# A two-layer vision tower on one core: the second mixture of experts moved from one-hot products to rows in DRAM

## The chip, the cores and the metric

The kernel runs on one core of a Trainium2 chip. Its metric is device time in microseconds (us), median of several runs. The core has TensorE (PE in the views; PEld is its weight load), VectorE (DVE), ScalarE (ACT), GpSimd (POOL) and SyncE (SP), each with its own instruction stream, which wait for one another by semaphores, and DMA queues that move data between DRAM and the on-chip memory. TensorE's clock has two levels, 1.2 and 2.4 GHz; the views print what was granted as a share of the higher one (0.50 and 1.00).

## What is computed

32 images give 544 tokens of D = 128 features. Layer 0 is a retention block and a mixture of 2 shared and 8 routed experts (the "first mixture"). Layer 1 is attention with mixed heads and a mixture of 32 experts, two of them for each token (the "second mixture"). The change lies in the second mixture, which the reference gives so (C is 43 here, N = 32, K = 2):

```python
probs = softmax(x_flat @ Wg)
vals, idx = top_k(probs, K); vals = vals / clip(vals.sum(-1), 1e-9)
a = idx.reshape(BTK); oh = one_hot(a, N)
rank = cumsum(oh, axis=0) - oh                 # place of a pair within its expert
pos = take_along_axis(rank, a[:, None], 1)[:, 0]
keep = pos < C                                 # at most C = 43 rows for an expert
dest = where(keep, a * C + pos, N * C)
buf = zeros((N * C, D)).at[dest].set(x_flat[token], mode='drop').reshape(N, C, D)
h = relu(einsum('ncd,ndh->nch', buf, W1) + b1[:, None, :])
o = (einsum('nch,nhd->ncd', h, W2) + b2[:, None, :]).reshape(N * C, D)
w = vals.reshape(BTK) * keep
y = segment_sum(o[minimum(dest, N * C - 1)] * w[:, None], token)
y = where(segment_sum(w, token) <= 1e-12, x_flat, y)
```

Before it x_flat is a layernorm of the token (mean and variance over D), and y is added to the token's residual h.

## The kernel before, in words

Tokens lie in G = 5 groups of 119 (the last has 68) on the partitions. An order written out by hand sets the program of each engine: every engine has its own block of code, and semaphores (`wait_ge`, `then_inc`) tie them. What follows names the stages in order of time.

**Layer 0.** Patches, retention, then the first mixture. Its router finds for each group the two experts (max, max_index), marks them, and TensorE counts places with products against `ones` and `before`. POOL then scatters the tokens' rows into DRAM (`rooms`) with ten indirect DMAs (L530), two for each group. SP waits for all of them and loads dense blocks of 128 rows (`xb`, L445). Each block is turned by TensorE (L1550), copied by DVE (`xbT`, L1026), run through up and down products with a 128 by 128 weight block (`w_ring`, loaded 8 ahead by SP), biased by DVE (`o_sb`, L1043) and scattered back to DRAM by row number with an indirect DMA of POOL (`o_rows`, L537). SP waits for all 16, loads the two result rows of each token (`o_tok`, L459), and DVE joins them to h (L1068, L1074). While the rows travel, TensorE works on the shared experts (`w_s`).

**Layer 1's attention** is a loop of iterations i over groups, skewed: in one iteration TensorE has `mix` of group i, `turn_probs` and `mix2` of i-1, `turn_attn` and `attend` of i-2, `project` of i-3. ACT has the exponential of i, and the copies `pT`, `attnT` (L728) and `aoT` (L734). DVE has the softmax, masks and the join of h (L1147), and from there the layernorm of the group, in which POOL takes the power -0.5 (L505).

**The second mixture's router** stands behind the loop: when all five groups are normed and their logits lie in bank 7, DVE works on all of them at once (L1173 to L1197): softmax, max, max_index, marks, places after TensorE's counts, slots and weights. Filler products of 512 columns (`fill(22, 2)`) stand between the logits and the counts on TensorE.

**The second mixture's experts** run in four quarters q of 8 experts with 44 slots. No row goes through DRAM: DVE builds one-hot matrices `disp` (119 by 352) from the slots, and TensorE gathers tokens with them as products (`gather`, once for the high and once for the low part of each number, 352 columns each), spreads the slots back (`spread`, `back`), runs the experts (`moe_up` 132 columns, `moe_down`), and combines (`combine`, 272 columns, high and low). At the end yT is copied (L772), turned back (L1866), joined (`ymoe`, L1296) and stored by SP (L469).

**SP's queue** loads inputs in a fixed order. `zeros` are written to `rooms` early, the first 8 `w_ring` loads follow the small inputs, and the second mixture's weights `m1`, `m2` are loaded when layernorm 2 is done.

Of the kernel before, what the change touches and what calls it, by code (L numbers as in the profile page):

```python
# [52 lines left out]
SLOTS = CAP + CAP % 2  # L53
CHUNK = 8
QS = EM // CHUNK
CW = CHUNK * SLOTS
ROOM = 64
PAIR = 2 * ROOM
FAR = 64
# [3 lines left out]
RSQRT_SEED = 0x5F3759DF  # L63
# [12 lines left out]
def build(nc, dram, out):  # L76
    with ExitStack() as ctx:
# [47 lines left out]
        slot_row = sb("slot_row", [GT, SLOTS])  # L125
        slot_col = sb("slot_col", [PAIR, 1])
        pair_sel = sb("pair_sel", [EM, EM // 2, PAIR], BF16)
        own_row = sb("own_row", [2 * CHUNK, CHUNK])
        ones_r = sb("ones_r", [2 * CHUNK, 128], F32R)
        moe_b1 = sb("moe_b1", [128, EM])  # L130
        moe_b2 = sb("moe_b2", [EM, D])
# [8 lines left out]
        probs = sb("probs", [GT, G, EM])  # L140
        picked = sb("picked", [GT, G, EM], BF16)
        second = sb("second", [GT, G, EM])
        top8 = sb("top8", [GT, G, 8])
        top_i = sb("top_i", [GT, G, 8], U32)
        top_f = sb("top_f", [GT, G, 8])
        r_max = sb("r_max", [GT, G])
        r_sum = sb("r_sum", [GT, G])
        weight = sb("weight", [GT, G, EM])
# [16 lines left out]
        pair_w = sb("pair_w", [GT, G, 2])  # L165
        fallback = sb("fallback", [GT, G])
        kept = sb("kept", [GT, G])
        mix_w = sb("mix_w", [GT, H, H, S])
# [8 lines left out]
        slots = sb("slots", [GT, G, EM])  # L177
# [6 lines left out]
        slotT = sb("slotT", [EM, T], BF16)  # L184
        x_hi = sb("x_hi", [GT, G, D], F32R)
        x_lo = sb("x_lo", [GT, G, D], F32R)
        buf = sb("buf", [128, 2, CW + 2 * SLOTS])
        pre = sb("pre", [128, CW])
        wrow = sb("wrow", [2 * CHUNK, 2, CW], F32R)
        back = sb("back", [PAIR, 8, T], F32R)  # L190
        yT = sb("yT", [128, T])
        w_hl = sb("w_hl", [GT, G * QS, 2 * CHUNK], F32R)
        weightT = sb("weightT", [EM, T])
# [38 lines left out]
        m1 = sb("m1", [128, EM, D])  # L232
        m2 = sb("m2", [128, EM, D])
        with ExitStack() as attention1:
# [6 lines left out]
        disp = sb("disp", [GT, 2, G, CW], F32R)  # L241
        mhid = sb("mhid", [128, QS, CHUNK, ROOM])
        o_hi = sb("o_hi", [PAIR, QS, 4 * D], F32R)
        o_lo = sb("o_lo", [PAIR, QS, 4 * D], F32R)

# [5 lines left out]
                 "slot_row", "slot_col", "pair_sel", "own_row", "m1", "m2"]  # L251
        together = (("m1", "m2"), ("w_ret_out", "centre_w", "gate_w", "gate_b", "iota", "route_c", "b1_cols", "sb2_all", "pair_ids", "spare_row"),
                    ("b2_all", "w_qkv", "w_out", "th1", "th2", "sel_m", "b_qk", "b_v", "b_out", "block", "block_scaled",
                     "router_w", "moe_b1", "moe_b2", "slot_row", "slot_col", "own_row"),
                    ("pair_sel", "before", "ones", "room_base"),
# [44 lines left out]
        shifted = sem("shifted")  # L300
        exp_ready = sem("exp_ready")
        weight_ready = sem("weight_ready")
        w_turned = sem("w_turned")
        wT_ready = sem("wT_ready")
# [50 lines left out]
        picked_ready = sem("picked_ready")  # L355
        rank_done = sem("rank_done")
        slots_ready = sem("slots_ready")
        gaps_zero = sem("gaps_zero")
        x_split = sem("x_split")
        w_split = sem("w_split")  # L360
        onehot_ready = sem("onehot_ready")
        gather_done = sem("gather_done")
        buf_ready = sem("buf_ready")
        wrow_done = sem("wrow_done")
        wrow_ready = sem("wrow_ready")
        wcast_done = sem("wcast_done")
        mup_done = sem("mup_done")
        relu_ready = sem("relu_ready")
        mhid_ready = sem("mhid_ready")
        mdown_done = sem("mdown_done")  # L370
        mout_hi = sem("mout_hi")
        mout_lo = sem("mout_lo")
        spread_done = sem("spread_done")
        back_ready = sem("back_ready")
        combined = sem("combined")
        yT_ready = sem("yT_ready")
        y_turned = sem("y_turned")
# [3 lines left out]
        rooms = nc.dram_tensor("rooms", (ROOMS, RW), F32).ap()  # L381
        o_rows = nc.dram_tensor("o_rows", (SPARE + 2 * T, D), F32).ap()
# [4 lines left out]
        blk = ctx.enter_context(nc.Block())  # L387

# [9 lines left out]
        def _(sp):  # L398
# [66 lines left out]


# [7 lines left out]
        def _(pool):  # L474
# [6 lines left out]
            nc.gpsimd.memset(probs[:], 0.0)  # L481
            nc.gpsimd.memset(slots[:], 0.0)
            nc.gpsimd.memset(second[:], 0.0)
            nc.gpsimd.memset(ones_r[:].bitcast(F32), 1.0)
# [25 lines left out]
            load("pair_sel", pair_sel[:], dram["pair_sel"])  # L510
# [54 lines left out]
            rstd(3)  # L565

            pool.wait_ge(xn_ready, 4 * G)
            nc.gpsimd.memset(buf[:, :, CW:], 0.0)
            nc.gpsimd.memset(mhid[:], 0.0).then_inc(gaps_zero, 1)
            pool.wait_ge(x_split, 1)  # L570
            nc.gpsimd.tensor_tensor(x_lo[:], xn[:], x_hi[:].bitcast(F32), ALU.subtract).then_inc(x_split, 1)
# [3 lines left out]
        def _(act):  # L575
# [55 lines left out]
            def deviation(g):  # L631

                act.wait_ge(aggr_ready, G + g + 1)
                nc.scalar.activation(ln_std[:, g:g + 1], mv[:, g, 1:2], ACT.Sqrt, bias=eps_col[:, 0:1]).then_inc(std_ready, 1)

            def second_copy(g):

                act.wait_ge(xn_ready, G + g + 1)
                act.wait_ge(ids_ready, 1)
                nc.scalar.copy(xm[0:rows(g), g, 1, 0:D], xm[0:rows(g), g, 0, 0:D]).then_inc(xm_ready, 1)  # L640
# [71 lines left out]
            for i in range(G + 2):  # L712
# [6 lines left out]
                if i < G:  # L719
                    n = rows(i)  # L720
                    act.wait_ge(mix_read, i + 1)
                    nc.scalar.activation(sm_e[0:n, i % 2], sm_e[0:n, i % 2], ACT.Exp).then_inc(sme_ready, 1)
                if 0 <= i - 2 < G:
                    g = i - 2
                    n = rows(g)
                    for p in range(2):
# [3 lines left out]
                                       ).then_inc(attnT_ready, 1)  # L730
                if 0 <= i - 2 < G:
# [6 lines left out]
            turn_out(3)  # L738
            nc.scalar.copy(x_hi[:], xn[:]).then_inc(x_split, 1)
            act.wait_ge(shifted, 1)  # L740
            nc.scalar.activation(probs[:], probs[:], ACT.Exp).then_inc(exp_ready, 1)

            for g in range(G):
                act.wait_ge(w_turned, g + 1)
                nc.scalar.copy(slotT[:, cols(g)], ps[0:EM, 3 + g % 4, 0:rows(g)]).then_inc(wT_ready, 1)

            def gathered(q):
                act.wait_ge(gather_done, q + 1)
                nc.scalar.copy(buf[:, q % 2, 0:CW], ps[:, 0, 0:CW]).then_inc(buf_ready, 1)

            gathered(0)
            for g in range(G):
                act.wait_ge(w_turned, G + g + 1)
                nc.scalar.copy(weightT[0:EM, cols(g)], ps[0:EM, 3 + g % 4, 0:rows(g)]).then_inc(wT_ready, 1)
# [21 lines left out]
        def _(dve):  # L776
# [424 lines left out]
            def onehots(q, g):  # L1201

                if q >= QS:
                    return
# [771 lines left out]
```

## Time and profile before

| | us |
|---|---|
| median of three runs | 238.38 (236.65, 238.38, 241.2) |
| the profiled execution | 237.75 |
| its span | 235.9 |
| PE busy | 211.2 (90%) |
| DVE busy | 119.1 (51%) |
| ACT busy | 79.7 (34%) |
| POOL busy | 52.6 (22%) |
| mean granted clock | 0.949 |

The span is what the trace covers; the profiled execution's own time is 1.85 us longer. All times within the trace count from the span's start. The stages stand there as follows: first mixture's scatter 56 to 70, its experts 75 to 107, attention 125 to 172, the second router 172 to 189, the second mixture's quarters 189 to 231, then the end.

### The profile page before, as it was taken

The numbers are of one execution on the slowest core, as the hardware profiler recorded it, in microseconds if no ns is written. First come the engines' busy times: TensorE is split into PE (matmuls) and PEld (weight loads), VectorE is DVE, ScalarE is ACT, GpSimd is POOL, SyncE is SP. The second block draws the span as 40 slices with busy tenths as digits, with TensorE's granted clock in tenths as the row PEclk, the third lists the DMA queues.
The fourth block names the chain that finished last, engine by engine and source line by source line (L and its number), as shares of the span: only waits on it lengthen the run. The fifth ranks groups of instructions, "written<-read, shape, count | busy, mean of one in ns | idle before, by whom it ended". The sixth has DMA issues, their size and how long they took to land.

```text
span 235.9 us, 4407 instructions
## 1 busy us (share of the span) xinstructions
PE 211.2 (90%) x1612; PEld 165.3 (70%) x1615; DVE 119.1 (51%) x415; ACT 79.7 (34%) x231; POOL 52.6 (22%) x86
## 2 busy tenths in 40 slices
PE   6999999988997899999679697998786999999982
PEld 2975667877775899999646577997653676776661
DVE  0034376886341222220771266666349668674942
ACT  2002355452448666650017412334320241321301
POOL 8007043003783254443120000000151000000000
PEclk9997999985569999999999999999999799999999
DMA  6969988930113299511229600000000000000001
GB/s 204 274 147 359 322 316 252 386 132 12 46 41 96 64 304 361 196 38 42 83 53 400 260 3 0 4 0 3 0 0 0 3 0 0 4 0 0 3 0 47
DMA packets 14711, 26.29 MB, mean 111 GB/s; under 512 B 4486, under 2 KB 9014, under 8 KB 14434
## 3 DMA queue, kind: packets, MB, share of 16 engines
q1 hardware_dynamic: 13010, 24.07, 29.9%
q0 software_dynamic: 1680, 1.94, 3.4%
q8 instruction: 13, 0.21, 0.4%
q14 instruction: 8, 0.07, 0.1%
HBM read 21.38 MB, written 4.81 MB: 111 GB/s over the span
## 4 chain that ended last, share of the span: by engine, by line
PE 76%; DVE 10%; ACT 6%; DMA 4%; issue 2%; POOL 0%; DVEq 0%; SPq 0%
PE ps L1303 72%; DMA patchesT<-in_patchesT 2%; DMA o_tok<-o_rows 1%; PE ps L1313 1%; PE ps L1677 1%; ACT attnT L728 1%; DVE dots_m L1110 1%; DMA o_rows<-o_sb,result_row 1%; ACT hid_b L703 1%; DVE h L1068 1%; DVE bn L787 1%; PE ps L1550 1%; ACT L697 1%; ACT L696 1%; ACT aoT L734 0%
## 5 line engine op out<-in xcount | busy, mean ns | idle before, releaser
L505 POOL TENSOR_TENSOR ln_rstd<-ln_var,minus_half 119x1 f32<-119x1 f32 x15 | 8.3, 557 | 71.2 <-DVE ln_var L795 71.0
L703 ACT ACTIVATE hid_b<-ps,w_ring 128x128 f32<-128x128 f32 x64 | 18.1, 365 | 10.9 <-PE ps L1303 10.9
L1241 DVE TENSOR_SCALAR back<-ps,slot_col 128x272 fp32r<-128x272 f32 x32 | 15.7, 497 | 10.9 <-PE ps L1303 10.8
L537 POOL DMA_INDIRECT o_rows<-o_sb,result_row x16 | 15.5, 970 | 20.5 <-DVE o_sb L1043 20.5
L580 ACT COPY xT<-ps 128x119 f32<-128x119 f32 (+1 forms) x20 | 4.9, 250 | 44.9 <-PE ps L1313 38.4
L1303 PE MATMUL ps<-w_ring,hid_b 128*128 128x128 f32 x128 | 17.1, 277 | 1.2 <-ACT hid_b L703 1.2
L1303 PE MATMUL ps<-xbT,w_ring 128*128 128x128 f32 x128 | 16.8, 275 | 0.0
L1303 PEld LDWEIGHTS ps<-w_ring,hid_b 128*128 128x128 f32 x128 | 15.5, 192 | 1.7 <-ACT hid_b L703 1.7
L1043 DVE TENSOR_TENSOR o_sb<-ps,b_all 128x128 f32<-128x128 f32 x16 | 4.7, 292 | 23.2 <-PE ps L1303 23.2
L1303 PE MATMUL ps<-filler 128*128 128x512 bf16 x45 | 14.3, 450 | 1.7 <-DVE filler L843 1.5
L1303 PEld LDWEIGHTS ps<-xbT,w_ring 128*128 128x128 f32 x128 | 15.5, 192 | 0.0
L530 POOL DMA_INDIRECT rooms<-xm,room x10 | 10.9, 1089 | 17.9 <-issue 17.9
L875 DVE TENSOR_TENSOR sd<-ps,decay 119x476 f32<-119x476 f32 (+1 forms) x20 | 10.8, 602 | 3.1 <-PE ps L1303 2.9
L1303 PE MATMUL ps<-mix_w,dots_m 119*119 119x136 f32 (+1 forms) x80 | 10.4, 283 | 1.2 <-DVE dots_m L1110 1.2
L1303 PE MATMUL ps<-xT,w_s 128*128 128x272 f32 x32 | 11.5, 527 | 0.0
L1303 PE MATMUL ps<-patch_w,patchesT 128*119 128x128 f32 (+1 forms) x60 | 10.6, 344 | 0.8 <-DMA patchesT<-in_patchesT 0.8
L1303 PEld LDWEIGHTS ps<-mix_w,dots_m 119*119 119x119 f32 (+1 forms) x80 | 9.5, 174 | 2.4 <-DVE dots_m L1110 1.4
L1303 PEld LDWEIGHTS ps<-patch_w,patchesT 128*119 128x119 f32 (+1 forms) x60 | 9.6, 233 | 2.2 <-issue 1.7
L1303 PE MATMUL ps<-w_s,hid_s 128*119 128x128 f32 (+1 forms) x80 | 9.2, 274 | 1.7 <-DVE h L1032 1.7
L1110 DVE TENSOR_TENSOR dots_m<-ps,block_scaled 119x476 f32<-119x476 f32 (+1 forms) x10 | 5.6, 605 | 9.7 <-PE ps L1303 9.7
L1303 PEld LDWEIGHTS ps<-w_s,hid_s 128*119 128x119 f32 (+1 forms) x80 | 8.8, 174 | 1.9 <-DVE h L1032 1.9
L1208 DVE TENSOR_TENSOR disp<-slots,slot_row 119x352 fp32r<-119x352 f32 (+1 forms) x20 | 9.7, 512 | 0.0
(242 smaller groups left out, 427.1 us busy)
## 6 DMA issues: line engine op xcount, KB each, us to landing
w_ring<-in_w_routed SPq DMA_DIRECT2D x16, 514.0 KB, 5.5
m<-in_m SPq DMA_DIRECT2D x2, 2048.0 KB, 10.1
rooms<-zeros SPq DMA_DIRECT2D x8, 330.0 KB, 6.3
patchesT<-in_patchesT SPq DMA_DIRECT2D x6, 272.0 KB, 5.7
xb<-rooms SPq DMA_DIRECT2D x16, 66.0 KB, 2.0
w_s<-in_w_s SPq DMA_DIRECT2D x2, 512.0 KB, 6.9
w_qkv<-in_w_qkv SPq DMA_DIRECT2D x1, 768.0 KB
b_all<-in_b_all SPq DMA_DIRECT2D x1, 512.0 KB
```

The costliest lines, as they stand in the source:

```text
L505: nc.gpsimd.tensor_tensor(ln_rstd[:, g:g + 1], ln_var[:, g:g + 1], minus_half[:], ALU.pow).then_inc(rstd_ready, 1)
L530: nc.gpsimd.indirect_dma_start(rooms[:], bass.IndirectOffsetOnAxis(ap=room[0:n, g, k:k + 1], axis=0), xm[0:n, g, k, :], None).then_inc(sca ...
L537: nc.gpsimd.indirect_dma_start(o_rows[:], bass.IndirectOffsetOnAxis(ap=result_row[:, b:b + 1], axis=0), o_sb[:, b, :], None).then_inc(o_sc ...
L580: nc.scalar.copy(xT[:, cols(g)], ps[:, TURN_BANK[layer] + g % 2, 0:rows(g)]).then_inc(xT_ready, 1)
L696: nc.scalar.activation(top_e[:], top_e[:], ACT.Exp).then_inc(top_exp, 1)
L703: nc.scalar.activation(hid_b[:, b % RING, c, :], ps[:, b % 2, c * BS:(c + 1) * BS], ACT.Gelu, bias=w_ring[:, b % WRING, FF + c:FF + c + 1] ...
L875: nc.vector.tensor_tensor(sd[0:n, g % 2, r, :, :, 0:n], src, decay[0:n, r, :, 0:n].unsqueeze(2).to_broadcast([n, 2, 2, n]), ALU.mult).then ...
L1043: nc.vector.tensor_tensor(o_sb[:, b, :], ps[:, 4 + b % 2, 0:D], bias, ALU.add).then_inc(block_out, 1)
L1110: nc.vector.tensor_tensor(dots_m[0:n, g % 2, p, :, 0:n], src, block_scaled[0:n, 0:n].unsqueeze(1).to_broadcast([n, 4, n]), ALU.mult).then_ ...
L1208: nc.vector.tensor_tensor(disp[0:m, q % 2, g].rearrange("p (e c) -> p e c", e=CHUNK), slots[0:m, g, q * CHUNK:(q + 1) * CHUNK].unsqueeze(2 ...
L1241: nc.vector.tensor_scalar(halves(back[:, (u // 2) % 8, :])[:, u % 2], ps[0:PAIR, 4 + u % 2, 0:HALF], slot_col[:, 0:1], None, ALU.is_equal) ...
L1303: return nc.tensor.matmul(out_, lhsT, rhs, start=first, stop=last)
```

## The change

The second mixture now takes the way of the first. Slots are 32 x 43 = 1376 dense rows.

- **Router by group.** It moves into the attention loop, which gets 2G (DVE, ACT) or 2G + 1 (PE) iterations. For group g: ACT `deviation` (square root) and DVE `root_inverse`, `normalised` in iteration g + 4 in place of POOL's power; TensorE `router_turn`, `router_logits` and DVE `pick2`, `mark2` in iteration g + 5; TensorE `slot_ranks` and DVE `place2` in g + 6. ACT loads the square root's table by a `warm` at the loop's iteration 4. Softmax is taken on the two largest logits alone, after the loop (`gap`, `pair_w2`).
- **Rows by DRAM.** POOL's `scatter2` sends each group's rows with two indirect DMAs to `rooms2`. SP waits for all ten and loads blocks `xb2` in three pieces. SP zeroes `rooms2` once, 0.73 MB, after the small inputs and ahead of the `w_ring` loads; it replaces three small loads there (and POOL loses `pair_sel`).
- **Experts.** 11 blocks of 128 slots are turned, 8 chunks of 4 experts have plain fp32 up and down products of 43 columns for each expert; ACT rectifies (4 for a chunk), DVE adds the bias, TensorE turns the results, ACT copies them, and POOL scatters them with 11 indirect DMAs to `o_rows` by the number that travelled with the row.
- **End.** SP waits for the 11, loads `o2_tok` (5 loads), DVE joins (`first_pair`, `ymoe`), SP stores.
- The one-hots, their high and low parts and the four quarters are gone. `fill(22, 2)` becomes `fill(12, 6)`, behind the last counts. `m1`, `m2` lie elsewhere in memory and are loaded under the same condition.

The diff, cut to its core:

```diff
 # SP
-            for name, tile in (("slot_row", slot_row), ("slot_col", slot_col),
-                               ("own_row", own_row)):
-                load(name, tile[:], dram[name])
+            sp.dma_start(rooms2[0:SLOTS, :].rearrange("(p a r) d -> p a (r d)", p=SLOTS // 16, a=4),
+                         zeros[0:SLOTS // 16, 0:4 * RW].unsqueeze(1).to_broadcast([SLOTS // 16, 4, 4 * RW])
+                         ).then_inc(rooms2_zero, 16)
...
+            sp.wait_ge(scattered2, 16 * 2 * G)
+            for p, (first, past_) in enumerate(PIECES):
+                whole = min(past_, SLOTS // BS)
+                sp.dma_start(xb2[:, first:whole, :], rooms2[first * BS:whole * BS, :].rearrange(
+                    "(b p) d -> p b d", p=BS)).then_inc(x2_loaded[p], 16)
...
+            sp.wait_ge(o2_scattered, 16 * NT)
+            for g in range(G):
+                sp.dma_start(o2_tok[0:rows(g), g, :, :], picked_rows[g * GT:g * GT + rows(g)]).then_inc(o2_loaded[g], 16)
 # ACT, attention loop
-            for i in range(G + 2):
+            for i in range(2 * G):
...
+                if i == G - 1:
+                    nc.scalar.activation(warm[:], eps_col[0:1, 0:1], ACT.Sqrt)
...
+                if 0 <= i - 4 < G:
+                    deviation(i - 4, 3)
+                if 0 <= i - 5 < G:
+                    g = i - 5
+                    act.wait_ge(xn_turned, 3 * G + g + 1)
+                    nc.scalar.copy(xT[:, cols(g)], ps[:, 0, 0:rows(g)]).then_inc(xT_ready, 1)
+                    second_copy(g, 3)
 # POOL
+            def scatter2(g):
+                n = rows(g)
+                pool.wait_ge(slot_ready, g + 1)
+                pool.wait_ge(xm_ready, G + g + 1)
+                for k in range(2):
+                    nc.gpsimd.indirect_dma_start(
+                        rooms2[:], bass.IndirectOffsetOnAxis(ap=slot[0:n, g, k:k + 1], axis=0),
+                        xm[0:n, g, k, :], None).then_inc(scattered2, 16)
...
 # PE
+            def slot_ranks(g):
+                n = rows(g)
+                pe.wait_ge(marks2_ready, g + 1)
+                for f in range(g):
+                    mm(ps[0:n, 1 + g % 2, 0:EM], ones[:, 0:n], either2[:, f, :], f == 0, False)
+                mm(ps[0:n, 1 + g % 2, 0:EM], before[0:n, 0:n], either2[0:n, g, :], g == 0, True).then_inc(rank2_done, 1)
...
+            here(pe, "m1", "m2")
+            fill(12, 6)
...
+            def slots_up(c):
+                pe.wait_ge(x2T_ready, turned_for(c))
+                if c >= 2:
+                    pe.wait_ge(hid2_ready, PER * (c - 1))
+                for k in range(PER):
+                    e = c * PER + k
+                    last = mm(ps[:, 2 + c % 2, k * CAP:(k + 1) * CAP], m1[:, e, :], x2T[:, e * CAP:(e + 1) * CAP])
+                last.then_inc(up2_done, 1)
...
+            for c in range(CHUNKS):
+                if c + 1 < CHUNKS:
+                    for b in range(turned_for(c), turned_for(c + 1)):
+                        slots_turned(b)
+                    slots_up(c + 1)
+                slots_down(c)
+                if c >= 1:
+                    results_turned(c - 1)
+            results_turned(CHUNKS - 1)
```

Three places show how the order moves. First, ACT in iterations 4 and 5 of the attention loop, with the change:

```order
L737 ACTIVATE sm_e<-sm_e 68x136 [waits mix_read]
L739 ACT_TABLE_LOAD
L739 ACTIVATE warm<-eps_col 1x1
L745 COPY attnT<-ps 119x476 [waits attn_turned] x2
L649 ACTIVATE ln_std<-mv,eps_col 119x1 [waits aggr_ready]
L758 COPY aoT<-ps 128x476 [waits pv_done]
L731 COPY pT<-ps 68x2x68 [waits p_turned]
```

Before, the copies `attnT`, `aoT` and `pT` followed the exponential with nothing between them; now a table load stands ahead of `attnT`, and the deviation between `attnT` and `aoT`.

Second, DVE's round for one group after the attention's own work has run out, with the change:

```order
L807 BN_AGGR mv<-bn 119x2 [waits stats_ready]
L1124 TENSOR_TENSOR place_of<-marks,ps 119x64 [waits rank2_done]
L1126 TENSOR_REDUCE slot_rank<-place_of 119x2 [waits dve_step]
L1127 TENSOR_TENSOR own_slot<-slot_rank,first_slot 119x2 [waits dve_step]
L1128 SCALAR_TENSOR_TENSOR spare_slot<-slot_rank,pair_ids 119x2
L1130 TENSOR_TENSOR slot<-own_slot,spare_slot 119x2 [waits dve_step]
L894 RECIPROCAL ln_rstd<-ln_std 119x1 [waits std_ready]
L900 TENSOR_SCALAR xm<-h,mv,ln_rstd 119x128 [waits var_ready]
L1104 MAX top<-ps 119x8 [waits logits_done]
L1105 MAX_INDEX top_i<-top,ps 119x8 [waits dve_step]
L1112 TENSOR_TENSOR marks<-iota,top_i 119x64 [waits picks_ready]
L1117 TENSOR_TENSOR either<-marks 119x32 [waits pick_marked]
```

Such a round runs once for each group, where before one pass over all groups did the router. (The row of `first_slot`, which nothing on TensorE waits for, is left out.)

Third, TensorE in the experts: a quarter before (`moe_up` with `spread` and the next gather), and two chunks of the change behind it.

```order
L1303 MATMUL ps<-buf,m 128x132 [waits relu_ready,gaps_zero,buf_ready]
L1303 MATMUL ps<-buf,m 128x132 x3
L1303 MATMUL ps<-slotT,pair_sel 128x272 [waits back_ready]
L1303 MATMUL ps<-buf,m 128x132 x4
L1303 MATMUL ps<-wrow,ones_r 128x352 [waits wrow_ready]
L1303 MATMUL ps<-slotT,pair_sel 128x272 [waits back_ready]
L1303 MATMUL ps<-disp,x_hi 128x352 [waits onehot_ready,buf_ready]
L1303 MATMUL ps<-disp,x_hi 128x352 [waits onehot_ready] x4
```

```order
L1724 MATMUL ps<-ident,xb2 128x128 [waits x2T_ready] x2
L1263 MATMUL ps<-x2T,m1 128x43 [waits hid2_ready,x2T_ready]
L1263 MATMUL ps<-x2T,m1 128x43 x3
L1263 MATMUL ps<-hid2,m2 128x43 [waits hid2_ready]
L1263 MATMUL ps<-hid2,m2 128x43 x3
L1753 MATMUL ps<-ident,o2T 128x128 [waits o2T_ready]
```

Products of 132 to 352 columns give place to products of 43 columns, and each chunk's first product waits for a block that TensorE has just turned and DVE has copied.

## Rows read from the trace of the kernel before

**Rows 1.** The page's costliest groups: instruction, count, busy us, mean ns of one, idle before.

```profile
L1303 PE MATMUL ps<-filler 128*128 128x512 bf16 x45 | 14.3, 450 | 1.7 <-DVE filler L843 1.5
```

**Rows 2.** Chain of waits, 186 to the end: start us, us, what.

```profile
189.13 31.47 PE ps L1303 x213
...
232.54 0.51 DVE ymoe L1296 x2
```

**Rows 3.** Chain of waits, 150 to 190.

```profile
171.99 0.30 DVE h L1147
...
182.18 0.19 DVE slots L1193
```

**Rows 4.** ACT's timeline in iteration 4 of attention: start us, us, instruction, idle before.

```profile
158.55 0.32 ACT L722 ACTIVATE sm_e<-sm_e 68x136 f32<-68x136 f32 x1
159.39 1.01 ACT L728 COPY attnT<-ps 119x476 f32<-119x476 f32 x2 [0.52 <-PE ps L1677]
```

**Rows 5.** Chain of waits, 54 to 78: first router, and a table load.

```profile
55.50 0.24 DVE top_i L924 x2
...
56.52 0.20 DVE first L932
...
56.81 0.18 DVE either L936
...
57.13 2.09 PE ps L1303 x11
...
74.06 1.28 ACT L696
```

**Rows 6.** POOL's timeline, end of the first mixture's scatter.

```profile
68.98 1.09 POOL L530 DMA_INDIRECT rooms<-xm,room  x1 [0.30 <-issue]
```

**Rows 7.** Timeline behind that scatter: load, first turns, first copy.

```profile
71.79 3.66 SPq L445 DMA_DIRECT2D xb<-rooms  x8
...
74.10 0.44 PE L1550 MATMUL ps<-ident,xb 128*128 128x128 f32 x2 [0.81 <-ACT hid_s L693]
74.57 0.29 DVE L1026 COPY xbT<-ps 128x128 f32<-128x128 f32 x1 [6.98 <-PE ps L1550]
```

**Rows 8.** Busy time by stretch: PE, PEld, DVE, ACT, POOL, granted clock, DMA share, GB/s.

```profile
48.00:52.00 4.00, 3.13 (x25) 2.68 (x24) 3.50 (x19) 1.75 (x9) 0.00 (x0) 0.96 0.29 113
52.00:64.00 12.00, 11.24 (x56) 9.09 (x54) 6.24 (x39) 4.75 (x15) 6.04 (x6) 0.50 0.11 25
...
69.00:71.00 2.00, 2.00 (x10) 1.36 (x8) 0.00 (x0) 1.43 (x2) 1.98 (x2) 1.00 0.14 29
79.00:106.00 27.00, 26.66 (x240) 26.47 (x239) 8.19 (x44) 16.07 (x57) 13.59 (x14) 1.00 0.63 209
...
180.00:183.00 3.00, 1.48 (x19) 1.11 (x19) 2.72 (x13) 0.28 (x2) 0.00 (x0) 1.00 0.00 0
...
185.00:188.00 3.00, 3.00 (x11) 2.25 (x12) 1.15 (x3) 0.45 (x1) 0.00 (x0) 0.50 0.00 0
```

**Rows 9.** TensorE's timeline, 64 to 71: the shared experts' products behind the first router.

```profile
63.96 7.35 PE L1303 MATMUL ps<-xT,w_s 128*128 128x272 f32 x20
```

**Rows 10.** Groups of TensorE's products in 52 to 64: instruction, count, busy us, mean ns.

```profile
L1303 PE MATMUL ps<-either,ones 119*119 119x8 bf16 x14 | 2.2, 247 | 0.0
```

**Rows 11.** Chain of waits, 100 to 116: end of the first mixture.

```profile
101.17 3.59 PE ps L1303 x32
...
107.28 0.30 DVE o_sb L1043
...
107.85 2.24 DMA o_rows<-o_sb,result_row
...
110.10 2.95 DMA o_tok<-o_rows
...
113.08 0.36 DVE h L1068
```

**Rows 12.** The page's DMA issues: names, count, KB each, us to landing.

```profile
rooms<-zeros SPq DMA_DIRECT2D x8, 330.0 KB, 6.3
```

More of the change, by code:

```diff
@@ L480, in _ @@
             nc.gpsimd.memset(sq[:, :, :, E16:E16 + 1], EPS)
[L481 to L484, printed above, removed]
+            nc.gpsimd.memset(slot_rank[:], 0.0)
             nc.gpsimd.memset(one[:], 1.0)
@@ new lines, in slots_out @@
+            def slots_out(b):
+                n = slots_of(b)
+                act.wait_ge(o2_turned, b + 1)
+                nc.scalar.copy(o2_sb[0:n, b, :], ps[0:n, 6 + b % 2, 0:D]).then_inc(o2_ready, 1)
+            rectified(0)
+            for c in range(CHUNKS):
+                if c + 1 < CHUNKS:
+                    rectified(c + 1)
+                if c >= 1:
+                    for b in range(whole_after(c - 2) if c >= 2 else 0, whole_after(c - 1)):
+                        slots_out(b)
@@ L775, in _ @@
+            for b in range(whole_after(CHUNKS - 2), NT):
+                slots_out(b)
         @blk.vector
@@ new lines, in slots_biased @@
+            def slots_biased(c):
+                dve.wait_ge(down2_done, c + 1)
+                own = slice(c * PER, (c + 1) * PER)
+                nc.vector.tensor_tensor(
+                    o2T[:, c * PER * CAP:(c + 1) * PER * CAP].rearrange("p (e s) -> p e s", e=PER),
+                    ps[:, 4 + c % 2, 0:PER * CAP].rearrange("p (e s) -> p e s", e=PER),
+                    moe_b2[:, own].unsqueeze(2).to_broadcast([128, PER, CAP]), ALU.add).then_inc(o2T_ready, 1)
+            for b in range(turned_for(0)):
+                slots_in(b)
@@ L1300, in _ @@
+            first_pair(0)
+            for g in range(G):
+                n = rows(g)
+                if g + 1 < G:
+                    first_pair(g + 1)
+                dve.wait_ge(first_paired, g + 1)
+                nc.vector.scalar_tensor_tensor(ymoe[0:n, g, :], o2_tok[0:n, g, 1, :], pair_w2[0:n, g, 1:2], h[0:n, g, :],
+                                               ALU.mult, ALU.add).then_inc(result_ready, 1)
         @blk.tensor
@@ L1722, in _ @@
                     mix2(i - 1)
+                if 0 <= i - 5 < G:
+                    router_logits(i - 5)
                 if 0 <= i - 2 < G:
                     attend(i - 2)
-            for g in range(3):
-                logits(3, g, 7, router_w)
-            turn_tokens(3, range(3, G), lambda g: logits(3, g, 7, router_w) if g >= 3 else None)
-            logits(3, G - 1, 7, router_w)
-            here(pe, "before", "ones", "moe_b2")
-            fill(22, 2)
-            pe.wait_ge(picked_ready, 1)
@@ L1735, in _ @@
-            for g in range(G):
-                n = rows(g)
-                for f in range(g):
-                    mm(ps[0:n, 5, g * EM:(g + 1) * EM], ones[:, 0:n], picked[:, f, :], f == 0, False)
-                last = mm(ps[0:n, 5, g * EM:(g + 1) * EM], before[0:n, 0:n], picked[0:n, g, :], g == 0, True)
-            last.then_inc(rank_done, 1)
-            turn(slots_ready, [1] * G, slots, w_turned, (wT_ready, 0), bank=3, banks=4)
-            here(pe, "m1", "m2", "pair_sel")
-            pe.wait_ge(x_split, 2)
```

608 lines of the change are left out of this document (222 added, 386 removed).

## The prediction, made before the changed kernel ran

> **What bounds the kernel now.** I read the profile from the end. The page gives PE 90% of the span, so the chain of waits is the next view. The reader is to see there that the last 47 us have two parts. From 189.13 on the chain is TensorE almost without a break [rows 2]: 31.47 us in one piece, then the last quarter's products, until the final join ends at 233.05 and the span at 235.9, 2.85 later. Before it, between the join of the last attention group at 171.99 and 189.13, the chain walks over DVE, POOL and ACT in small steps [rows 3]: this is the second router, 17.1 us. So TensorE's work bounds the experts and hand-offs between engines bound the router. The third view is the clock by stretch [rows 8]: 1.00 in the first mixture's experts (79 to 106), 0.50 in the first router (52 to 64) and for a moment at 185 to 188. The first mixture already sends rows through DRAM, so its own rows price most of what the change adds [rows 5 to 7, 11].
>
> **Attention loop.** The router of a group moves into the loop. ACT is free at 158.87 and starts `attnT` of group 2 at 159.39 [rows 4]. A table load of 1.28 (the last of [rows 5]) now stands between, so that copy starts about 1.0 later, and it is what `attend` waits for. Behind it DVE has, for each group, some eleven small router instructions ahead of or between the attention's masks, and ACT a deviation and two copies; I add 1.5 for what of it lies on the path (bounds 0 and 4: no cover at all would be 11 x 0.2 in each of two iterations). The last join comes at about 174.5 instead of 171.99. The place of group 0 stands one iteration ahead of that: slot(0) at 172.
>
> **Router rounds.** Behind the loop's attention part each group costs one serial round: TensorE counts, DVE places, TensorE turns and multiplies the next group's tokens, DVE picks and marks, TensorE counts again. Eleven DVE instructions at 0.12 to 0.20 [rows 5] (two picks 0.24, marks 0.20, either 0.18) are 2.0; counts of one to five passes and two logit passes at 0.19 (2.09 over 11, [rows 5]) are 1.0; some five hand-offs of below 0.1 add 0.4. One round is 3.4 us, and four more groups put slot(4) at 172 + 13.6 = 185.6. Before, the last slots were written at 182.18 [rows 3]. So the router by group, though it starts earlier, ends about 3 later: one pass for five groups costs DVE hardly more than a pass for one.
>
> **Scatter and load.** Eight of ten POOL calls hide under the rounds (two of 1.39 in 3.4). The last two do not: 185.7 + 2 x 1.39 [rows 6] = 188.5. The first mixture's load was issued 1.72 after the last call's end (70.07 to 71.79), and its first turn ran 2.31 later [rows 6, 7]: 188.5 + 1.72 + 2.31 = 192.5 for the first turn of a block. The weights' softmax (ACT exponential, some ten DVE steps of 0.2) and the fillers (12 x 0.45 = 5.4, [rows 1]) lie under these 6.9 us, at no cost. The first up product stood at 189.13 before, so the stage begins 3.4 late.
>
> **Experts.** 32 experts x 2 products x 2 passes (an fp32 product shows as two passes in this trace) are 128; with 11 + 11 turns, 150 passes. A pass is bound here by its 128 weight columns, not by its 43 moving ones, so the prices come from rows with small or equal columns: 0.112 at the high clock level (3.59 over 32, [rows 11]), and at the low one 0.19 x 128/119 = 0.204 [rows 5], since those eleven passes lie in the stretch with 0.50. That is 16.8 or 30.7 us. Each of 8 chunks also waits for a block's turn, copy (0.29, [rows 7]) and two hand-offs, in which PE has nothing else queued: 0.45 at the high level, 0.65 at the low one, 3.6 or 5.2 in all. ACT's four rectifications and DVE's bias of a chunk lie beside the other chunk's products. The stage takes 20.4 or 35.9, and which of the two depends on the clock.
>
> **The clock.** It fell near the end of 48 to 52, in which PE counted 3.13 us busy of 4; then it stayed at 0.50 through 52 to 64 with PE counted busy 11.24 of 12 [rows 8], in small products such as the counts of 8 columns [rows 10]. It was 1.00 again at 69 to 71, in the middle of 272-column products in a row [rows 8, 9]. It fell a second time after 180 to 183, PE 1.48 of 3 busy with counts and turns, and was 0.50 at 185 to 188 [rows 8]. The new rounds from 172 to 186 are as sparse as that stretch, so the clock falls there. The fillers may bring it back, but then PE waits 2 to 4 us for rows from DRAM, and passes of 43 columns with a bubble in each chunk follow, which resemble the first router's passes more than the 128-column ones of 79 to 106. I take the low level for the whole stage.
>
> The Trainium skill ("TensorE: Matmul & The Clock Gate", section "Why this matters for your kernels") says otherwise: what drops the clock is a long idle gap between bursts of products. By that the experts, without long gaps, would run at the high level once up there. The trace speaks against it as a full rule: before the first fall PE was counted busy 78% of the stretch [rows 8]. By the rule the sum would be rival A's.
>
> **The end.** After the last down products come a bias, two turns and a copy (0.45). From the copy to the first join the first mixture took 107.28 to 113.08, 5.80 [rows 11], of it the scatter 2.24 and the load 2.95; two blocks are left here, so one more POOL call of 1.39 [rows 6]: 7.2. Ten joins of 0.36 [rows 11] are 3.6, against five before, and the store to the end stays 2.85. Together 14.1. Stage and end are thus 34.5 or 50.0, where before 189.13 to the span's end took 46.8: at the low level the change gives back 3.2 there beside the 3.4 by which the stage begins later, at the high level it wins 12.3.
>
> **SP and POOL.** The zeroing of `rooms2` (0.73 MB) goes ahead of the `w_ring` loads. A 330 KB zeroing landed in 6.3 [rows 12]; 2.2 times that is 14 us. DMA share was 0.11 in 52 to 64 [rows 8], so the loads have room to be 14 late before TensorE wants the first at about 75, where its first block is turned [rows 7]. Cost nothing; without that room up to a few us. POOL's scatter takes no other work's turn: the memsets that stood there are gone.
>
> **Sum** for the likeliest case: 192.5 + 35.9 + 14.1 = 242.5 of span; with 1.85 outside it 244.35, set against the profiled execution's 237.75. The median of the runs is 0.6 higher. I say **244.5**. Own range 240 to 250: rounds of 3.0 to 4.0 (-1.6, +2.4), the loop's 0 to 4 (-1.5, +2.5), first blocks still at the high level (up to -2), bubbles 0.45 to 0.8 (-1.6, +1.2).
>
> **Rival A, ends faster: the clock is high in the experts.** The place is the stretch from the first turn on. If the fillers bring the clock back and the chunks keep it, the stage takes 20.4: 192.5 + 20.4 + 14.1 + 1.85 = 228.9. If it returns or falls on the way, something between, up to 240; against the profiled execution's 237.75 it decides the sign once 6.6 of the 15.5 us between the two prices are saved, that is with less than some 57% of the stage at the low level. For it: 1.00 held at 79 to 106 with the same kind of sequence, turn, up, down, at 128 columns. Against: the two falls. Chance 0.28, most of it at 229 to 234.
>
> **Rival B: the rounds are longer.** If DVE's attention masks and the rounds get into one another's way, or a hand-off costs 0.15, a round is 4.5 and the low clock holds: +4.4, about 249, up to 253. For it: the chain of 171.99 to 182.18 consists of such hand-offs alone. Against: half of the rounds run after the masks are gone. Chance 0.10.
>
> **Rival C: the change doesn't relieve TensorE.** If the scatter, or the late `w_ring` loads, set the end in place of the products, both clocks give about the time before, 236 to 242: the saving of the experts is spent on waits for DRAM. Chance 0.06.
>
> **How the numbers follow.** The forecast has 0.56, A 0.28, B 0.10, C 0.06. A measurement of this kernel can tell about 2% from no change, 233.6 to 243.1. Faster: A but for its upper part, 0.24. Same: A's rest 0.04, C 0.05, and the forecast's lower end (240 to 243) 0.11, together 0.20. Slower: 0.56. The range 229 to 249.5 leaves out B's upper half and the edges of A and the forecast, 0.15 to 0.2.
>
> **What would show it.** The granted clock from the first `xb2` turn to the last `o2T` turn: 0.50 in most of it for the forecast, 1.00 for A. The start of that first turn: 192.5; past 196 speaks for B. One pass of `m1` against the next: 0.2 or 0.11. `slot` of group 4 near 185.6, rounds 3.4 apart. `attnT` of group 2 about 1.0 later than 159.39. From the last `o2_sb` copy to the first join about 7. PE's wait for the first `w_ring` block unchanged near 75. The forecast is wrong if the clock is high in the experts, or if the scatter ends far from 188.5.

## The result, and the profile after

The changed kernel takes 249.52 us (median of 10 runs, 244.48 to 253.92), the kernel before 239.21 on the same occasions (10 runs, 236.65 to 244.23). The ratio is 1.0295, with a 95% interval of 1.022 to 1.037: slower. (It sets the least disturbed runs of both against each other, so it lies below the ratio of the medians.) Forecast were 244.5, a range of 229 to 249.5, and slower with 0.56. The median lies 5.0 above the forecast, at the very end of the range (0.02 past it); the forecast's own ratio to the kernel before, 244.5 to 238.38, is 1.026. The profiled execution took 247.7, its span is 245.6, the mean granted clock 0.813 against 0.949 before.

First the view on which the forecast hung: busy time by stretch of the changed kernel (columns as in [rows 8], the third from the end is the granted clock).

```profile
133.00:140.00 7.00, 6.58 (x34) 5.85 (x35) 2.17 (x5) 0.01 (x1) 0.00 (x0) 0.51 0.00 1
140.00:177.00 37.00, 30.49 (x316) 26.89 (x314) 22.15 (x76) 13.38 (x35) 2.03 (x2) 1.00 0.01 3
178.00:191.00 13.00, 8.03 (x30) 3.81 (x31) 9.12 (x54) 2.65 (x7) 8.70 (x8) 0.50 0.14 37
192.00:194.00 2.00, 0.06 (x1) 0.06 (x2) 0.00 (x0) 0.00 (x0) 0.00 (x0) 1.00 0.52 117
195.00:231.00 36.00, 33.16 (x147) 30.22 (x148) 5.33 (x20) 9.13 (x41) 7.34 (x8) 0.50 0.06 18
```

The reader is to see three things. The clock is down in the router's rounds (178 to 191). It is up again at 192 to 194, behind the fillers, while TensorE does nothing. And it is 0.50 from 195 to 231, through the whole of the experts, although TensorE counts 33.16 us busy of 36 there. The first row is a fall that the forecast did not have: at 133 to 140, in attention's first products. The fillers that stand ahead of the rise end at 191.05:

```profile
186.15 4.90 PE L1263 MATMUL ps<-filler 128*128 128x512 bf16 x11 [0.22 <-issue]
```

The chain of waits of the changed kernel, at the places that the forecast priced (start us, us, what):

```profile
161.09 0.32 ACT sm_e L737
161.42 1.28 ACT L739
162.72 0.20 ACT warm L739
162.92 0.88 ACT attnT L745 x2
...
188.84 2.83 DMA rooms<-xm,slot
191.68 2.21 DMA xb<-rooms
...
193.94 0.35 PE ps L1724
194.31 0.50 DVE x2T L1225 x2
...
220.28 3.64 PE ps L1263 x16
...
234.19 2.17 DMA o_rows<-o_sb,result_row
...
238.06 4.33 DMA o_tok<-o_rows
```

The table load stands between the last group's exponential (`sm_e`) and `attnT`, as costed. The scatter's last call starts at 188.84, the load is issued at 191.68, and the first block is turned at 193.94 (the first mixture's pair was 68.98 and 71.79, [rows 6, 7]). A chunk's 16 passes take 3.64 where the first mixture's 32 took 3.59 [rows 11]. DVE's timeline gives the router and the end (start us, us, instruction, idle before):

```profile
173.61 0.16 DVE L1130 TENSOR_TENSOR slot<-own_slot,spare_slot 119x2 uint32<-119x2 f32 x1
...
186.73 0.16 DVE L1130 TENSOR_TENSOR slot<-own_slot,spare_slot 68x2 uint32<-68x2 f32 x1
...
239.08 0.35 DVE L1247 SCALAR_TENSOR_TENSOR h<-o_tok,pair_w,h 119x128 f32<-119x128 f32 x1 [8.37 <-DMA o_tok<-o_rows]
```

Four rounds take 13.1 us, and the first join follows the last block's copy (231.28) after 7.8.

### The profile page after: what moved, and what is told of

Its sections match the earlier page's. It is cut to its first block, busy times and chain, and to the rows that moved or that the text cites. A ratio compares the mean times of both kernels' runs of the same rounds, so it can differ in the third digit from the quotient of the medians.

```text
span 245.6 us, 4049 instructions
## 1 busy us (share of the span) xinstructions
PE 201.3 (82%) x1438; PEld 164.9 (67%) x1440; DVE 98.2 (40%) x399; ACT 80.3 (33%) x235; POOL 66.6 (27%) x95
## 4 chain that ended last, share of the span: by engine, by line
PE 66%; DVE 8%; DMA 8%; ACT 6%; issue 4%; POOL 4%; SPq 1%; POOLq 1%; DVEq 0%
PE ps L1263 62%; POOL rooms L570 4%; DMA o_tok<-o_rows 3%; DMA o_rows<-o_sb,result_row 2%; DMA patchesT<-in_patchesT 1%; DVE x2T L1225 1%; DMA rooms<-xm,slot 1%; ACT attnT L745 1%; DVE dots_m L1095 1%; PE ps L1631 1%; DMA xb<-rooms 1%; ACT hid_b L718 1%; PE ps L1753 1%; SPq L467 1%; PE ps L1724 1%
## 5 line engine op out<-in xcount | busy, mean ns | idle before, releaser
L570 POOL DMA_INDIRECT rooms<-xm,slot x10 | 10.9, 1092 | 58.3 <-ACT xm L655 53.9
L535 POOL DMA_INDIRECT o_rows<-o_sb,result_row x16 | 15.5, 971 | 20.4 <-DVE o_sb L1028 20.4
L578 POOL DMA_INDIRECT o_rows<-o_sb,result_row x11 | 10.5, 957 | 34.6 <-ACT o_sb L778 33.4
L1263 PEld LDWEIGHTS ps<-x2T,m 128*128 128x128 f32 x64 | 14.2, 327 | 6.0 <-DVE x2T L1225 6.0
L1263 PE MATMUL ps<-x2T,m 128*128 128x43 f32 x64 | 15.5, 423 | 3.1 <-DVE x2T L1225 3.1
L771 ACT ACTIVATE hid<-ps,moe_b 128x43 f32<-128x43 f32 x32 | 6.8, 297 | 26.4 <-PE ps L1263 26.4
L1263 PE MATMUL ps<-hid,m 128*128 128x43 f32 x64 | 15.2, 418 | 0.0
L1263 PEld LDWEIGHTS ps<-hid,m 128*128 128x128 f32 x64 | 14.6, 333 | 0.0
L1231 DVE TENSOR_TENSOR o2T<-ps,moe_b 128x172 f32<-128x172 f32 x8 | 2.7, 336 | 27.8 <-PE ps L1263 27.8
L1263 PE MATMUL ps<-filler 128*128 128x512 bf16 x28 | 12.2, 593 | 1.9 <-DVE filler L828 1.5
L504 POOL TENSOR_TENSOR ln_rstd<-ln_var,minus_half 119x1 f32<-119x1 f32 x10 | 5.6, 562 | 21.8 <-DVE ln_var L811 21.6
## 6 DMA issues: line engine op xcount, KB each, us to landing
m<-in_m SPq DMA_DIRECT2D x2, 2048.0 KB, 10.1
```

What stands on the lines that cost most here:

```text
L504: nc.gpsimd.tensor_tensor(ln_rstd[:, g:g + 1], ln_var[:, g:g + 1], minus_half[:], ALU.pow).then_inc(rstd_ready, 1)
L535: nc.gpsimd.indirect_dma_start(o_rows[:], bass.IndirectOffsetOnAxis(ap=result_row[:, b:b + 1], axis=0), o_sb[:, b, :], None).then_inc(o_sc ...
L570: nc.gpsimd.indirect_dma_start(rooms2[:], bass.IndirectOffsetOnAxis(ap=slot[0:n, g, k:k + 1], axis=0), xm[0:n, g, k, :], None).then_inc(sc ...
L578: nc.gpsimd.indirect_dma_start(o_rows[:], bass.IndirectOffsetOnAxis(ap=result_row2[0:n, b:b + 1], axis=0), o2_sb[0:n, b, :], None).then_in ...
L771: nc.scalar.activation(hid2[:, e * CAP:(e + 1) * CAP], ps[:, 2 + c % 2, k * CAP:(k + 1) * CAP], ACT.Relu, bias=moe_b1[:, e:e + 1]).then_in ...
L1231: nc.vector.tensor_tensor(o2T[:, c * PER * CAP:(c + 1) * PER * CAP].rearrange("p (e s) -> p e s", e=PER), ps[:, 4 + c % 2, 0:PER * CAP].re ...
```

## The experiments

Stage means here: from the first turn of an `xb2` block to the start of the last `o2_sb` copies; it is 37.3 in the changed kernel (193.94 to 231.28). Each median stands beside that of the kernel before on the same chip.

**Width of the products (e1).** Three theories were to be told apart: that the narrow products keep the clock down (N), that the idle wait for rows ahead of the experts put it down (G), that the waits in each chunk did (B).

```diff
-                for k in range(PER):
+                for k in reversed(range(PER)):
                     e = c * PER + k
-                    last = mm(ps[:, 2 + c % 2, k * CAP:(k + 1) * CAP], m1[:, e, :], x2T[:, e * CAP:(e + 1) * CAP])
+                    b = 2 if e >= 2 else 0
+                    last = mm(ps[:, 2 + c % 2, (k + 2 - b) * CAP:(k + 3) * CAP], m1[:, e, :],
+                              x2T[:, (e - b) * CAP:(e + 1) * CAP])
```

(and the same in `slots_down`; ACT and DVE read the bank two slots further on). By this edit 60 of the 64 products become wide; those of the first two experts stay at 43 columns. 

> The changed kernel with 62 of the 64 expert products widened from 43 to 129 moving columns (each also recomputes the two experts' columns before its own, which are then written over); the same number of passes, all waits as they were. Theory N (narrow products cannot bring the clock back): the clock still falls in the wait for the rows, but comes back to 1.00 a few us into the experts; a pass is then 0.11 in place of 0.23, the stage from first turn to last result copy takes 22 to 26 in place of 37.3, the time is 233 to 238. Theory G (the idle wait for DRAM ahead of the experts puts the clock down, the width has no part in it): 0.50 through the whole stage, a pass 0.23, 246 to 249 as before the edit.

Measured: 236.78 against 235.79, ratio 1.006 (1.001 to 1.010). Busy time by stretch of the profiled execution (242.41):

```profile
196.00:199.00 3.00, 0.29 (x2) 0.00 (x0) 0.00 (x0) 0.00 (x0) 0.00 (x0) 1.00 0.31 62
200.00:206.00 6.00, 5.23 (x24) 4.74 (x23) 0.96 (x4) 1.57 (x8) 0.00 (x0) 0.50 0.20 58
207.00:224.00 17.00, 14.37 (x116) 13.13 (x117) 3.73 (x16) 7.09 (x32) 5.86 (x7) 1.00 0.07 23
```

The clock falls at the first turn (199.52), behind the wait for the rows, but comes back inside the experts and stays, with TensorE less busy (14.37 of 17) than in the row with 0.50 above. The stage takes 25.7 (199.52 to 225.24). Same number of passes, same waits, three times the moving columns: N holds, B falls, and G is not enough. The extra columns hardly cost time. At the low level the down passes of 129 columns last 422 ns in the mean (200 to 206), those of 43 columns in the changed kernel 418 (196 to 230), and only the first pass behind a wait is longer (0.58 for 0.44 us); at the high level eight wide ones take 0.89 from start to start, 0.111 each:

```profile
208.39 1.06 PE L1263 MATMUL ps<-hid,m 128*128 128x129 f32 x8
209.28 0.27 PE L1757 MATMUL ps<-ident,o2T 128*128 128x128 f32 x1
```

**No idle gap (e2).** `fill(12, 6)` becomes `fill(26, 6)`. 

> The changed kernel with 26 fillers in place of 12 behind the last counts, so that TensorE is busy until the first rows land near 194; products stay at 43 columns. Theory G: no idle gap, so the clock is 1.00 from the first turn to the last and the stage takes about 21: 230 to 234. Theory N: the clock is 1.00 at the first turn and falls to 0.50 within some us, at most 3 us are won: 244 to 248.

Measured: 246.14 against 235.79, ratio 1.044 (1.034 to 1.054). First the clock by stretch in the profiled execution (253.53), then TensorE's timeline where it falls:

```profile
198.00:203.00 5.00, 4.16 (x23) 2.23 (x21) 0.74 (x4) 0.24 (x2) 0.00 (x0) 1.00 0.66 142
204.00:236.00 32.00, 29.74 (x135) 27.38 (x135) 4.54 (x17) 8.04 (x36) 6.70 (x7) 0.50 0.04 13
```

```profile
192.88 7.67 PE L1263 MATMUL ps<-filler 128*128 128x512 bf16 x25 [0.22 <-issue]
200.66 0.44 PE L1724 MATMUL ps<-ident,xb 128*128 128x128 f32 x2
201.58 1.09 PE L1263 MATMUL ps<-x2T,m 128*128 128x43 f32 x8 [0.47 <-DVE x2T L1225]
202.93 0.33 PE L1724 MATMUL ps<-ident,xb 128*128 128x128 f32 x1 [0.26 <-DMA xb<-rooms]
203.64 1.65 PE L1263 MATMUL ps<-x2T,m 128*128 128x43 f32 x8 [0.38 <-DVE x2T L1225]
```

The fillers end 0.11 before the first turn, which runs at the high level (200.66). Behind it no idle is longer than 0.47; by 204 the clock is down all the same, and it stays down. The stage takes 36.6. G falls.

**No gap and no waits (e3).** With 26 fillers, each chunk's blocks are turned one chunk earlier:

```diff
             for c in range(CHUNKS):
                 if c + 1 < CHUNKS:
-                    for b in range(turned_for(c), turned_for(c + 1)):
-                        slots_turned(b)
                     slots_up(c + 1)
+                if c + 2 < CHUNKS:
+                    for b in range(turned_for(c + 1), turned_for(c + 2)):
+                        slots_turned(b)
                 slots_down(c)
```

(DVE's copies move in the same way, and the turns for chunk 1 stand ahead of the loop.) 

> As with 26 fillers, and each chunk's blocks are turned one chunk earlier, so that TensorE does not wait for DVE's copy in each chunk; products stay at 43 columns. If the small waits in each chunk (theory B) keep the clock down, or theory G holds: 1.00 throughout, stage 17 to 18, 227 to 231. Theory N: the clock falls to 0.50 soon after the first turn all the same; only the waits are saved, 8 times 0.3 to 0.45, so the stage takes 32 to 35 and the time is 241 to 245.

Measured: 239.85 against 235.79 (four runs, no interval), a microsecond below what N expected.

```profile
184.00:190.00 6.00, 4.63 (x22) 1.89 (x20) 1.90 (x9) 0.00 (x0) 1.11 (x1) 1.00 0.34 81
191.00:221.00 30.00, 29.43 (x144) 28.85 (x143) 5.26 (x19) 9.10 (x41) 7.21 (x8) 0.50 0.05 16
```

The clock is lost soon after the first turn (189.31), behind an idle of 1.12 and two short waits. Then TensorE is busy 29.43 of 30, and its clock is 0.50: with hardly a wait, narrow products do not win it back. The stage takes 32.1, inside N's 32 to 35, so the waits were worth 5 us.

**All three (e4).** Wide, early turns, 26 fillers. 

> Wide products, early turns and 26 fillers together. Theories N and G both expect a clock of 1.00 in the whole stage: 150 passes at 0.112 with hardly a wait, 17 to 19, and 226 to 231 in all, faster than the kernel before. If the clock is at 0.50 here too, both fall.

Measured: 232.04 against 235.79 (four runs, no interval). The stage takes 18.8, at 1.00:

```profile
197.00:218.00 21.00, 19.72 (x160) 17.44 (x157) 6.04 (x23) 9.04 (x41) 6.72 (x7) 1.00 0.19 55
```

Eight passes take 0.89 in the chain of this run, 0.111 each. Against e3 only the width differs, and the stage is 13.3 shorter: that is the clock. The median is a microsecond above what was expected (the four runs took 227.89 to 235.5). In the profiled execution, 235.5, the router came late: it had the low clock from 166 on.

**DVE's order in the loop (e5).** The loop costs more than the table load; the question was whether masks wait behind the new normalisation.

```diff
-                if 0 <= i - 4 < G:
-                    root_inverse(i - 4, 3)
-                    normalised(i - 4, 3)
...
-                if 0 <= i - 5 < G:
-                    pick2(i - 5)
-                    mark2(i - 5)
...
                                 [m, 4, m // S, S]), ALU.mult).then_inc(attn_ready, 1)
+                if 0 <= i - 4 < G:
+                    root_inverse(i - 4, 3)
+                    normalised(i - 4, 3)
+                if 0 <= i - 5 < G:
+                    pick2(i - 5)
+                    mark2(i - 5)
```

> The changed kernel with one order edited: in DVE's iterations of the attention loop the router's normalisation, picks and marks of a group stand behind the attention masks of that iteration, not ahead of them. Theory L (the masks of groups 3 and 4 wait in DVE's queue behind a normalisation that waits for ACT's deviation, which waits for the table load and for attnT): attn of group 3 starts right after its mix2 in place of 2.2 us later, group 4 likewise; the last join of h comes 2 to 4 us earlier, and the end by 1.5 to 4 of it: 243 to 246 on a chip where the changed kernel takes 247. Theory P (POOL's ten scatter calls set the end of the router anyway): the scatter ends within 0.5 of where it did, and the time is the same.

Measured: 246.34 against 235.31, ratio 1.046 (1.036 to 1.057), no gain over the changed kernel's 1.03, which was measured on other occasions. DVE's timeline, first of the changed kernel, then of this run:

```profile
165.02 1.20 DVE L1185 TENSOR_TENSOR attn<-ps,block 119x476 f32<-119x476 f32 x2
...
171.25 0.78 DVE L1185 TENSOR_TENSOR attn<-ps,block 68x272 f32<-68x272 f32 x2
```

```profile
159.90 1.21 DVE L1179 TENSOR_TENSOR attn<-ps,block 119x476 f32<-119x476 f32 x2
...
165.21 0.79 DVE L1179 TENSOR_TENSOR attn<-ps,block 68x272 f32<-68x272 f32 x2 [0.78 <-PE ps L1263]
```

Counted from the exponential of group 4 (161.09 and 158.18) the masks start at 3.9 and 10.2 before the edit, at 1.7 and 7.0 with it: they did wait. But the last slot is written 27.8 after that exponential, against 25.6. The clock fell at 168 in this run, while the last attention products were still to come, and between 177 and 178 in the other. So the part of theory L on the masks is shown, its gain at the end is not; it was within what the clock's fall moves. P is not shown either: counted from the exponential, the scatter ended 2 later, not within 0.5.

**No fillers (e6).** `fill(12, 6)` becomes `fill(0, 6)`. 

> The changed kernel without its 12 fillers behind the last counts. By theory N they buy nothing, since what they bring back is lost with the first narrow products and the wait before them: within 1 us of the changed kernel. If they had shortened the experts, 2 us or more would be lost.

Measured: 248.59 against 235.31; the stage takes 37.5 (192.12 to 229.60), one row of 0.50 throughout:

```profile
167.00:230.00 63.00, 45.04 (x217) 39.69 (x216) 18.91 (x100) 14.51 (x59) 18.62 (x19) 0.50 0.10 28
```

The stage is as long as with 12 fillers: they bought nothing there. (Four runs with no interval, and no run of the changed kernel beside them; by the time alone it would be inconclusive.)

**Everything (e7).** e4's edits and e5's order. 

> Wide products, early turns, 26 fillers and DVE's new order together. By theories N and L 2 to 4 us below the version without the new order: 228 to 230 where that took 232 and the kernel before 235.8, ratio to before 0.965 to 0.98. By theory P 231 to 233.

Measured: 228.45 against 235.31, ratio 0.957 (0.947 to 0.967), by the medians 0.971. That it is faster than the kernel before is plain, for each of its six runs (222.47 to 231.81) lies below each of that kernel's eleven on this chip (232.37 to 241.0); by how much is less sure. The stage is again 18.8, at 1.00:

```profile
189.00:212.00 23.00, 21.01 (x167) 18.12 (x164) 6.37 (x25) 9.08 (x41) 6.98 (x8) 1.00 0.19 52
```

Theory L's share can be read only roughly: from the exponential to the last slot it is 29.3 here and 30.3 in e6, where the clock fell at nearly the same distances. By this pair the new order is worth about 1 us, not 2 to 4.

**The rounds' clock (e8, e9).** TensorE gets fillers in the rounds: one behind `router_turn` from iteration 7 on, four at the end of iterations 6 to 9.

```diff
                 if 0 <= i - 5 < G:
                     router_turn(i - 5)
+                    if i >= 7:
+                        fill(1, 5)
...
                 if 0 <= i - 2 < G:
                     attend(i - 2)
+                if 6 <= i < 2 * G:
+                    fill(4, 5)
```

e8 has them on top of e7, with 36 fillers behind the last counts. 

> As the version with wide products, early turns and DVE's new order, and TensorE gets fillers in the router's rounds too (four behind each group's logits, one behind each turn, 36 in place of 26 behind the last counts). Theory R (the low clock in the rounds is a second cost of the sparse router: from the exponential of group 4 to the last slot the runs took 25.6 where the clock fell late and 31.5 where it fell early): the clock comes back within the first two rounds, the last slot is written 26 to 28 after that exponential in place of 29.3, and the time is 1.5 to 3.5 lower than without, 225 to 227.5. Rival: the rounds are hand-offs and POOL calls, which the clock does not touch, and the fillers only delay the counts: 228 to 231.

Measured: 228.32 against 238.05, ratio 0.970 (0.960 to 0.981). The clock comes back between 174 and 175 and holds to the end of the experts:

```profile
168.00:174.00 6.00, 5.65 (x34) 4.12 (x36) 1.98 (x14) 1.03 (x4) 2.22 (x2) 0.50 0.08 21
175.00:189.00 14.00, 12.19 (x65) 5.28 (x64) 8.32 (x49) 2.65 (x7) 7.88 (x8) 1.00 0.18 43
189.00:208.00 19.00, 17.33 (x149) 16.59 (x149) 6.04 (x23) 9.04 (x41) 6.73 (x7) 1.00 0.18 53
```

From the exponential to the last slot it takes 26.7 (155.33 to 182.02), inside the expected 26 to 28, and 2.6 less than in e7. Not all of that need be the fillers: e7 has a fall of some 3 us at 161 to 165, which e8 has not. The whole time, 228.32, lies where the rival had it (228 to 231), not theory R (225 to 227.5), and against e7 it is not resolved: the two intervals against the kernel before overlap, and the two ran on different chips. Some of the gain is lost at POOL. The last two rounds take 2.80 and 2.22, hardly longer or shorter than two scatter calls of 1.39, so the last group's calls wait for those ahead of them: from the last slot to the last call's start it is 2.40 here, where e9, whose calls find POOL free, has 1.87.

e9 has the round fillers alone on the changed kernel. 

> The changed kernel with the same fillers in the rounds and nothing else. Theory N: the experts run at 0.50 all the same, so at most what the rounds win is seen: 242 to 246. If a high clock on arrival were enough, the experts would hold it: 230 to 234.

Measured: 245.47 against 238.05, ratio 1.046 (1.033 to 1.060).

```profile
187.00:189.00 2.00, 0.22 (x2) 0.00 (x0) 0.22 (x1) 0.00 (x0) 0.00 (x0) 1.00 0.08 18
190.00:228.00 38.00, 33.89 (x149) 30.56 (x149) 5.99 (x23) 9.16 (x41) 7.21 (x8) 0.50 0.11 31
```

The high clock is lost in the wait before the first turn (190.90), the experts do not bring it back, and the stage takes 37.5, as N says.

## Why the prediction was right

**The mechanism held.** The forecast was that the new stage gives back on a low clock what it saves in products. The experts ran at 0.50 from 195 to 231, the stage took 37.3 against 35.9 plus the 0.45 that the forecast counted to the end, and e1 and e4 show the cause by its reverse: with wide products, and nothing else that lowers the work, the stage falls to 25.7, and to 18.8 with early turns and 26 fillers too. The forecast named three things together, the wait for rows, the narrow products and the waits in each chunk; of these the narrow products alone keep the clock down (e3), and the other two do not where the products are wide (e1). Rival A needed the narrow products to hold a clock that was brought up; e2 and e3 brought it up to the first turn, and both lost it. With rival A goes, as the only way to lose the clock, the rule that the prediction set against the rows, of the Trainium skill, "TensorE: Matmul & The Clock Gate", section "Why this matters for your kernels": e2 had no idle longer than 0.47 from the first turn to the fall, and 0.11 before it. An idle gap is one way (e1's fall before 200, behind 3.22 of idle); narrow products with short waits are another, for with the same waits the wide ones of e1 hold the clock from 206 to the end of the stage.

**How the span came out.** It is 245.6 where the forecast had 242.5. Of these 3.1, the first turn has 1.4 (193.94 instead of 192.5), the stage 1.0 and the end 0.7.

**A pass** was costed at 0.204 and measured 0.214. In the first four rows (the changed kernel) the 16 passes of a chunk start at 220.28, and the turn behind them at 223.71, 3.43 later; the 3.64 of the chain runs on to the end of the last record. Passes ahead of which TensorE did not wait are no faster: in the other four (e3) eight take 1.71, 216.54 to 218.25. (The eight ahead of those read 1.57, because the first two of them start only 0.07 apart, right behind the turn.)

```profile
219.47 0.42 PE L1724 MATMUL ps<-ident,xb 128*128 128x128 f32 x1
220.28 1.94 PE L1263 MATMUL ps<-x2T,m 128*128 128x43 f32 x8 [0.38 <-DVE x2T L1225]
222.00 1.91 PE L1263 MATMUL ps<-hid,m 128*128 128x43 f32 x8
223.71 0.45 PE L1753 MATMUL ps<-ident,o2T 128*128 128x128 f32 x1
```

```profile
214.73 0.45 PE L1753 MATMUL ps<-ident,o2T 128*128 128x128 f32 x1
214.97 1.77 PE L1263 MATMUL ps<-x2T,m 128*128 128x43 f32 x8
216.54 1.91 PE L1263 MATMUL ps<-hid,m 128*128 128x43 f32 x8
218.25 0.67 PE L1753 MATMUL ps<-ident,o2T 128*128 128x128 f32 x2
```

Counted like this, from each start to TensorE's next, the 128 passes of the products take 27.3, forecast 26.1, and all else in the stage, the turns, copies and waits, 10.0 instead of 10.1. So the price of a pass is the term that was too small, and the waits were sized right: e3 takes them away and wins 5.2, eight times the 0.65 that was put down. The idle that the timeline lists ahead of the chunks adds up to 3.1 alone. Most of the rest shows from turn to product: with the wait a chunk's first product starts 0.81 after its turn, without it a product starts 0.24 after one.

**The loop.** Its table load was sized right: `attnT` of group 2 starts 1.42 behind the end of the exponential instead of 0.52 [rows 4], 0.90 for the 1.0 forecast. For the rest 1.5 was too little: the last join comes 17.3 behind the start of that exponential instead of 13.4 [rows 3, 4], 3.8 in place of 2.5. The masks' wait behind the normalisation would account for most of it: with e5's order those of groups 3 and 4 start 2.2 and 3.1 earlier.

**The rounds** took 13.1 for four, forecast 13.6, at the low clock that was forecast (0.50 at 178 to 191). The last call of the scatter ended near 190.0, not 188.5: the whole stream stood 2.54 later already at the exponential of group 4 (161.09 against 158.55, [rows 4]). This is the fall at 133 to 140, in instructions that the change does not touch and that ran at 1.00 before. In e3, e6, e8 and e9 the traces have no such fall there, in e1, e2, e4, e5 and e7 they have one. So I take it for chance rather than for a cost of the change, but the trace of before does not show one, and this stays open. Without it the span would be near 243 by my estimate (245.6 less 2.54). That the scatter is only 1.5 late, though the last join came 3.8 late (178.3 instead of 174.5), is luck: `slot` of group 0 was put 2.5 ahead of that join and stood 4.7 ahead of it.

**The end** took 14.3 from the last copy, forecast 14.1 with the 0.45 in it. The first join came 7.8 behind the copy, not 7.2, and the joins wait one by one for their loads (the last of five lands at 242.4, 4.33 after its issue, where the first mixture's chain showed 2.95, [rows 11]).

**No cost** was put down for the zeroing, the fillers and the weights' softmax. The shared experts' products behind the first mixture's last block start at 106.65, where they started at 106.97 before, their last ones at 113.46 instead of 114.07: the zeroing ahead of `w_ring` made nothing late. The stage of e6, without fillers, is as long as with them. The softmax stands nowhere in the chain.

**One reading** of the forecast needs putting right: the last 47 us are the stretch from 189.13 on alone; with the router ahead of it the two parts make 64.

## What to carry to other kernels

Where a pass takes no longer with more moving columns, extra ones can keep the clock up: here 43 columns widened to 129 took 12 us off a stage with all its waits, more than fillers (e2) and early turns (e3) did without them. A cost that one reads off a stretch at one clock must be asked again for the stretch in which the work will stand; look at what the engine did there before the clock fell, not only at whether it was busy. And a wait inside a loop costs more than the idle that the timeline lists for it: here 0.65 a chunk, with 0.35 to 0.47 listed.

## What the runs showed of the hardware

The granted clock can rise while the engine idles: in the changed kernel it was 0.50 up to the end of the fillers (191.05) and 1.00 at 192 to 194, with TensorE busy 0.06 of 2. And the place where it falls changes between runs of nearly the same program: from the exponential of group 4 to the last slot the traces read 25.6 where it fell late (between 177 and 178) and 31.5 in e1, e2 and e4, where it fell at 165 to 167. Up to that slot the four programs are the same. About 6 us of one kernel's span hang on that, and the profiled executions of e1, e2 and e4 took 5.6, 7.4 and 3.5 more than their medians.
